# A mixture layer sorted by expert: 35 blocks of 128 slots in place of nine passes over all tokens

**Trace summary.** The page is one execution under the profiler, slowest core; times in us unless marked ns, Lnnn a source line. Parts: engine busy times, 40 slices in busy tenths (PEclk is TensorE's granted clock), DMA queues, the critical chain, the costliest instruction groups (busy, mean ns, idle before and its releaser), DMA issues. The chain is left out here.

```text
span 6779.0 us, 132296 instructions
## 1 busy us (share of the span) xinstructions
PE 5818.9 (86%) x50712; PEld 4021.4 (59%) x50712; DVE 4641.6 (68%) x9319; ACT 3247.7 (48%) x6074; POOL 1946.2 (29%) x1429
## 2 busy tenths in 40 slices
PE   2888988896699999789995999999999758888887
PEld 1777777773477777654443444444444537777776
DVE  6888888873477777623335877777777438777774
ACT  0666666663355555422222444444444215555552
POOL 4676666650222222100000111111111013333330
PEclk6999999997799999899997999999999869999998
DMA  4555555540666666300001000000000048788780
GB/s 108 126 124 122 122 120 124 124 109 20 117 133 132 132 131 129 59 26 17 26 9 27 14 19 14 16 16 14 19 14 9 4 90 149 140 147 148 147 143 12
DMA packets 359115, 534.19 MB, mean 79 GB/s; under 512 B 113540, under 2 KB 240768, under 8 KB 358192
## 3 DMA queue, kind: packets, MB, share of 16 engines
q1 hardware_dynamic: 358528, 526.39, 37.7%
HBM read 408.78 MB, written 117.47 MB: 78 GB/s over the span
## 5 line engine op out<-in xcount | busy, mean ns | idle before, releaser
L635 DVE CUSTOM_DVE_ANT_0 attn_logits<-attn_scores,attn_shift 112x750 f32<-112x750 f32 x1024 | 943.2, 930 | 466.5 <-PE attn_scores L452 465.6
L555 ACT ACTIVATE attn_probs_t<-attn_pt 125x448 f32<-125x448 f32 x1536 | 831.3, 542 | 786.3 <-PE attn_pt L467 766.1
L467 PEld LDWEIGHTS attn_pt<-ident,attn_logits 112*125 112x125 f32 x6144 | 868.4, 191 | 222.7 <-issue 80.2
L467 PE MATMUL attn_pt<-ident,attn_logits 112*125 112x112 f32 x6144 | 928.0, 274 | 68.3 <-DVE attn_logits L649 42.1
L2024 PE MATMUL attn2k_pk<-attn_wk,attn2k_cn_t 128*125 128x512 f32 x1536 | 738.1, 602 | 42.8 <-ACT attn2k_cn_t L2095 40.0
L2035 PE MATMUL attn2k_pg<-attn2k_kn,attn2k_cn 125*128 125x512 f32 x1536 | 725.0, 594 | 5.4 <-ACT attn2k_gram L2103 3.2
L2190 DVE TENSOR_REDUCE attn2k_ss<-attn2k_sq 125x16 f32<-125x1024 f32 x384 | 467.0, 1216 | 256.9 <-ACT attn2k_sq L2132 256.8
L389 POOL CAST attn_k_parts<-xn_t 128x500 bf16<-128x500 f32 x192 | 199.3, 1038 | 1406.4 <-DVE xn_t L605 1406.3
L1141 ACT ACTIVATE attn_probs_t<-attn_pt 125x448 f32<-125x448 f32 x768 | 414.9, 540 | 306.3 <-PE attn_pt L1029 304.0
L2132 ACT ACTIVATE attn2k_sq<-attn2k_pk 125x1024 f32<-125x1024 f32 x384 | 391.9, 1021 | 325.1 <-PE attn2k_pk L2024 324.9
L452 PE MATMUL attn_scores<-attn_k_packed,attn_q_blocks 96*112 96x375 bf16 x2048 | 523.6, 338 | 20.1 <-POOL attn_q_blocks L379 13.5
(11 more groups left out here) (304 smaller groups left out, 11284.1 us busy)
## 6 DMA issues: line engine op xcount, KB each, us to landing
attn_k_packed<-k_scratch SPq DMA_DIRECT2D x384, 375.0 KB, 5.9
attn_k_packed<-k_scratch SPq DMA_DIRECT2D x384, 187.5 KB, 3.9
k_scratch<-attn_k_parts SPq DMA_DIRECT2D x64, 1125.0 KB, 7.4
attn_ctx_t<-in_ctx_t SPq DMA_DIRECT2D x64, 750.0 KB, 7.3
k_scratch<-attn_k_parts SPq DMA_DIRECT2D x96, 375.0 KB, 4.6
attn_ctx_t<-in_ctx_t SPq DMA_DIRECT2D x96, 250.0 KB, 5.3
attn2k_ctx<-in_ctx SPq DMA_DIRECT2D x32, 750.0 KB
attn_mask_in<-in_mask SPq DMA_DIRECT2D x192, 109.4 KB
```

What stands on the lines that cost most here:

```text
L467: last = pe.transpose(pt[(3 * at + t) % 2][0:KC, (c % 4) * PAIR:(c % 4 + 1) * PAIR], logits[:, at % 3, c * KC:(c + 1) * KC], g.ident[0:PAI ...
L555: act.activation(probs_t[0:KC, p // 4, 4 * t:4 * t + 4, (p % 4) * PAIR:(p % 4 + 1) * PAIR], pt[(3 * at + t) % 2][0:KC, 0:QUAD].rearrange(" ...
L635: dve.tensor_tensor_reduce(out=logits[:, at % 3, cols].rearrange("p (b k) -> p b k", b=2), in0=scores[h][0:PAIR, :, 0:QTR], in1=shift[:, n ...
```

**Starting point.**

| what | us |
|---|---|
| median of three runs (6773.36 to 6797.97) | 6783.69 |
| the profiled execution's own time | 6781.02 |
| its span in the trace | 6779.0 |
| PE busy in the span | 5818.9 (86%) |
| DVE busy | 4641.6 (68%) |
| ACT busy | 3247.7 (48%) |
| POOL busy | 1946.2 (29%) |

**Computes.**

```python
def _L1_ffn_ref(hidden_states, gate_weight, shared_gate_up, shared_down, experts_gate_up, experts_down):
    E, TOPK, I = 8, 2, 938
    def _swiglu(x, gate_up, down):
        h = jnp.einsum('bsd,fd->bsf', x, gate_up)
        g, u = jnp.split(h, 2, axis=-1)
        return jnp.einsum('bsi,di->bsd', jax.nn.silu(g) * u, down)
    x = hidden_states
    out = _swiglu(x, shared_gate_up, shared_down)
    logits = jnp.einsum('bsd,ed->bse', x, gate_weight)
    probs = jax.nn.softmax(logits.astype(jnp.float32), axis=-1)
    top_p, sel = jax.lax.top_k(probs, TOPK)
    top_p = top_p / (jnp.sum(top_p, axis=-1, keepdims=True) + 1e-08)
    cw = jnp.sum(top_p[..., None] * jax.nn.one_hot(sel, E, dtype=top_p.dtype), axis=2)
    for e in range(E):
        out = out + cw[..., e:e + 1] * _swiglu(x, experts_gate_up[e], experts_down[e])
    return out
...
    x = x + jnp.tanh(g_ffn[1]) * _L1_ffn_ref(_layernorm(x, axis=-1), ...)
```

**Patch.** The layer no longer computes every expert for every token. `sort_tokens` computes the two experts of each token and gives each (token, expert) pair a slot, sorted by expert, each expert's slots starting on a block of 128; 35 blocks hold every possible split. All weights of the 9 experts lie in on-chip memory at once, chunks padded to 8 x 118. Rows of the normalized tokens, kept by the normalization in `g.rows`, are scattered to the slots in DRAM by 32 indirect transfers; blocks are read four at a time, turned, and computed with their expert's weights, the up weights copied to `up_now`, the down weights addressed by a register. The results go to DRAM and are gathered back by 32 indirect transfers. The shared expert's 16 tiles run half ahead of the blocks and half behind them. The last step adds into `g.x` with the gate, so the next normalization gets no `gate`. The removed lines of `ffn1` stand above in the kernel before.

```diff
--- before.py
+++ after.py
-def norm(nc, g, name, gate=None, out=None, twice=None, only_y=None):
+def norm(nc, g, name, gate=None, out=None, twice=None, only_y=None, rows=None):
-        xn = r.sb("xn", [PAIR, TILES, D])
+        xn = rows if rows is not None else r.sb("xn", [PAIR, TILES, D])
...
+BLK = 128
+NB = (2 * T - E) // BLK + E
+FULL1 = F1C * F1K
+STEPS1 = T // BLK
+def sort_tokens(nc, g, a, o):
+    r = scope(nc, "sort")
     with r.ctx:
...
+                sp.dma_start(wr[:], a["router1"]).then_inc(loaded, 16)
+                sp.dma_start(order[:], a["c_order"].partition_broadcast(PAIR)).then_inc(loaded, 16)
+                sp.dma_start(earlier[:], a["c_earlier"]).then_inc(loaded, 16)
+                sp.dma_start(steps_at[:], a["c_steps"].partition_broadcast(PAIR)).then_inc(loaded, 16)
+                sp.dma_start(before[:].rearrange("p e f -> p (e f)"),
+                             a["c_before"].partition_broadcast(PAIR)).then_inc(loaded, 16)
+                sp.dma_start(blocks_at[:], a["c_blocks"].partition_broadcast(1)).then_inc(loaded, 16)
+                sp.dma_start(o.up[:, E, :], a["shared_up_t"]).then_inc(o.shared_in, 16)
+                sp.dma_start(o.down[:, E, :, :], a["shared_down_t"]).then_inc(o.shared_in, 16)
+                sp.wait_ge(zeros_ready, 1)
+                for b in range(0, NB, 4):
+                    n = min(4, NB - b)
+                    sp.dma_start(o.slots_in[b * BLK:(b + n) * BLK, :].rearrange("(b p) d -> p b d", p=BLK),
+                                 zeros[:, 0:n, :]).then_inc(o.slots_zeroed, 16)
+                for e in range(E):
+                    sp.dma_start(o.up[:, e, :], a["experts_up_t"][e]).then_inc(o.experts_in, 16)
+                    sp.dma_start(o.down[:, e, :, :], a["experts_down_t"][e]).then_inc(o.experts_in, 16)
+                sp.wait_ge(o.slots_zeroed, 16 * ((NB + 3) // 4))
+            @block.gpsimd
+            def _(pool):
+                pool.memset(zeros[:], 0.0).then_inc(zeros_ready, 1)
             @block.tensor
             def _(pe):
...
+                pe.wait_ge(loaded, 96)
+                for t in range(TILES):
+                    last = pe.matmul(pl[0:PAIR, t, :], g.xn_t[:, t * PAIR:(t + 1) * PAIR], wr[:],
+                                     start=True, stop=True)
+                last.then_inc(logits_ready, 1)
+                pe.wait_ge(hot_ready, 1)
+                flat = hot[:].rearrange("p t e -> p (t e)")
+                pe.matmul(ptotal[0:PAIR].rearrange("p t e -> p (t e)"), ones[:], flat,
+                          start=True, stop=True).then_inc(rank_ready, 1)
+                pe.matmul(prank[0:PAIR].rearrange("p t e -> p (t e)"), earlier[:], flat,
+                          start=True, stop=True).then_inc(rank_ready, 1)
             @block.scalar
             def _(act):
...
+                act.wait_ge(arg_ready, 1)
+                act.activation(p[:], p[:], ACT.Exp).then_inc(exp_ready, 1)
+            @block.vector
+            def _(dve):
...
+                do(dve.tensor_tensor(t1[:], t1[:], prank[0:PAIR, :, :], ALU.add))
+                for one_hot, s, n in ((hot1, s1, 0), (hot2, s2, 1)):
+                    do(dve.tensor_tensor(p[:], one_hot[:], t1[:], ALU.mult))
+                    do(dve.tensor_reduce(s[:], p[:], AX.X, ALU.add))
+                    do(dve.tensor_copy(o.slot[:, n, :], s[:]))
...
+def ffn1(nc, g, a):
+    r = scope(nc, "ffn1")
+    with r.ctx:
+        o = Names()
+        o.up, o.down = r.sb("up", [D, E + 1, 2 * FULL1]), r.sb("down", [F1C, E + 1, F1K, D])
+        o.weight, o.slot = r.sb("weight", [PAIR, 2, TILES]), r.sb("slot", [PAIR, 2, TILES], I32)
+        o.expert = r.sb("expert", [1, NB], I32)
+        o.slots_in = nc.dram_tensor("slots_in", (NB * BLK, D), F32, kind="Internal").ap()
+        slots_out = nc.dram_tensor("slots_out", (NB * BLK, D), F32, kind="Internal").ap()
+        o.shared_in, o.experts_in, o.slots_zeroed = (r.sem(n) for n in ("shared_in", "experts_in", "slots_zeroed"))
+        sort_tokens(nc, g, a, o)
...
+        up_now = r.sb("up_now", [D, 2, 2 * FULL1])
+        total, back = r.sb("total", [PAIR, TILES, D]), r.sb("back", [PAIR, 2, TILES, D])
...
+        half = TILES // 2
+        units = [("tile", t) for t in range(half)] + [("block", b) for b in range(NB)] + \
+            [("tile", t) for t in range(half, TILES)]
+        N = 2 * len(units)
+        quads = (NB + 3) // 4
+        size = lambda c: min(4, NB - 4 * c)
+        width = lambda u: PAIR if units[u][0] == "tile" else BLK
+        stored = lambda s: 16 * len(range(s, NB, 4))
+        with nc.Block() as block:
+            @block.sync
+            def _(sp):
+                def load(c):
+                    if c == 0:
+                        sp.wait_ge(scattered, 16 * 2 * TILES)
+                    wait(sp, turned, c - 2)
+                    sp.dma_start(rows_in[:, c % 3, 0:size(c), :],
+                                 o.slots_in[4 * c * BLK:(4 * c + size(c)) * BLK, :].rearrange(
+                                     "(b p) d -> p b d", p=BLK)).then_inc(block_in[c % 3], 16)
+                load(0)
+                load(1)
+                for b in range(NB):
+                    if b % 4 == 0 and b // 4 + 2 < quads:
+                        load(b // 4 + 2)
+                    sp.wait_ge(taken, half + b + 1)
+                    sp.dma_start(slots_out[b * BLK:(b + 1) * BLK, :], rows_out[:, b % 4, :]).then_inc(
+                        block_out[b % 4], 16)
             @block.gpsimd
             def _(pool):
...
+                for t in range(TILES):
+                    for n in (0, 1):
+                        pool.indirect_dma_start(
+                            o.slots_in, bass.IndirectOffsetOnAxis(o.slot[:, n, t:t + 1], 0),
+                            g.rows[:, t, :], None).then_inc(scattered, 16)
+                for s in range(4):
+                    pool.wait_ge(block_out[s], stored(s))
+                for t in range(TILES):
+                    for n in (0, 1):
+                        pool.indirect_dma_start(
+                            back[:, n, t, :], None, slots_out,
+                            bass.IndirectOffsetOnAxis(o.slot[:, n, t:t + 1], 0)).then_inc(gathered[t // 4], 16)
+            @block.tensor
+            def _(pe):
+                chosen = {}
+                def turn(c):
+                    pe.wait_ge(block_in[c % 3], 16 * (c // 3 + 1))
+                    wait(pe, rows_ready, c)
+                    for i in range(size(c)):
+                        last = pe.transpose(pt[:, i * BLK:(i + 1) * BLK], rows_in[:, c % 3, i, :], g.ident[:])
+                    last.then_inc(turned, 1)
+                def up(i):
+                    u, part = divmod(i, 2)
+                    kind, n = units[u]
+                    w = width(u)
+                    if kind == "tile":
+                        src = g.xn_t[:, n * PAIR:(n + 1) * PAIR]
+                    else:
+                        src = rows_t[:, n // 4 % 2, n % 4 * BLK:(n % 4 + 1) * BLK]
+                        if part == 0:
+                            if n == 0:
+                                pe.wait_ge(o.experts_in, 16 * 2 * E)
+                                turn(0)
+                            if n % 4 == 1 and n // 4 + 1 < quads:
+                                turn(n // 4 + 1)
+                            if n % 4 == 0:
+                                pe.wait_ge(rows_ready, n // 4 + 1)
+                            chosen[n] = pe.value_load(o.expert[0:1, n:n + 1], min_val=0, max_val=E - 1)
+                            pe.wait_ge(chosen_up, n + 1)
+                    w_up = o.up[:, E, :] if kind == "tile" else up_now[:, n % 2, :]
+                    wait(pe, h_ready, i - 1)
+                    for k in range(4):
+                        for bank, at in ((pg, 0), (pu, FULL1)):
+                            at += (4 * part + k) * F1C
+                            last = pe.matmul(bank[i % 2][0:F1C, k * w:(k + 1) * w], w_up[:, at:at + F1C], src,
+                                             start=True, stop=True)
+                    last.then_inc(up_ready, 1)
+                def down(i):
+                    u, part = divmod(i, 2)
+                    w = width(u)
+                    kind, n = units[u]
+                    w_down = lambda k: o.down[:, E, k, :] if kind == "tile" else \
+                        o.down[:].rearrange("p e k d -> p (e k d)")[:, bass.ds(chosen[n] * (F1K * D) + k * D, D)]
+                    pe.wait_ge(h_ready, i + 1)
+                    if part == 0:
+                        wait(pe, taken, u - 1)
+                    for k in range(4):
+                        last = pe.matmul(py[u % 2][0:w, 0:D], h[:, i % 2, k * w:(k + 1) * w],
+                                         w_down(4 * part + k), start=(part == 0 and k == 0),
+                                         stop=(part == 1 and k == 3))
+                    last.then_inc(down_ready, 1)
```

(168 more changed lines are left out.)

19 lines of the change are left out of this document (4 added, 15 removed).

**Effect.** The edit saved 4.0% of the run time.

| what | before | after |
|---|---|---|
| median, us | 6778.97 (6773.36 to 6797.97, 4 runs) | 6514.01 (6504.37 to 6515.96, 4 runs) |
| ratio, 95% interval | | 0.9602 (0.9579 to 0.9624) |
| span of the profiled execution, us | 6779.0 | 6502.6 |
| PE busy, us (share) | 5818.9 (86%) | 5404.3 (83%) |

The kernel became 265 us faster. The first view is the windows of the kernel after, which answers the earlier trace rows: stretch, us, then busy time (instructions) of PE, PEld, DVE, ACT and POOL, the granted clock, the DMA share and GB/s.

The account below looks back on a forecast made before the run. TensorE's 864 products of 448 columns were taken to bound the layer; 25 + 30 + 65 + 245 + 65 + 5 - 7 = 428 us would replace 717, 289 us less, giving 6495 us, range 6400 to 6620.

Parts of the forecast that it names:

- the sum of 428 us for the new layer: Layer from the logits' start: 25 + 30 + 65 + 245 + 65 + 5 - 7 = 428 us for 717.
- A block at 7.0 us, 245 us for 35: Expert blocks on TensorE: 24 products at 0.281 us, 6.7 us, with the transpose 7.0; 35 blocks 245 us.
- VectorE stays behind TensorE, at 4.0 us a block: In each block: weight copy 2.6 us plus two products 1.4 us, 4.0 us, so VectorE stays behind TensorE.
- SyncE holds the sort for 30 us while it issues the experts' loads: End of the sort: SyncE must first issue all experts' loads, held up by a full queue; 30 us, an estimate.
- Scatters and gathers set the two groups of tiles, at 65 us each: Around the blocks: 32 scatters, later 32 gathers, 2 us each, 65 us per group, outlasting 47 us of shared tiles.
- Sums at the end of 5 us: End of the layer: the final sums add 5 us.
- The sort at 25 us, and 7 us off the next normalization: Sort, logits' 6.14 us and a VectorE chain: some 25 us in all; next normalization loses its transposes, minus 7 us.
- The clock: Scatter phase: TensorE, no longer being fed, may lower its clock for a while; no size given.
- The two things feared: Serial indirect transfers at 5.9 us (250 us more), register loads stretching blocks to 9.5 us (90 more): 6835 us; slower 0.03.

**Why the prediction was right, and where its steps missed.**

The time was forecast at 6495 us with 6400 to 6620 us, and came out at 6514.01 us, 265 us less than before. The main cause of the outcome is the one forecast: TensorE bounded the layer, and the sorted form makes far fewer products. Shown by count: with 91 useless blocks added, so that the sorted layer had about as many units of work as the nine passes over 16 tiles (142 for 144, a unit being the 24 products of one tile or block), the kernel took 6994.12 us, 480.1 us more and 219 us above the 6775.17 us of the kernel before, with TensorE busy for 660.00 of 660.00 us among the blocks. Those units have 11% more columns than the nine passes; with as many, at 5.28 us a block, the kernel would still be some 145 us above the one before, an estimate. But that the sum of 428 us for the new layer came within 21 us of the measured 449 us (455.1 us to the last sum, less the 5.9 us by which the next normalization begins sooner behind it) is luck, as errors of opposite sign offset each other:

- **A block at 7.0 us, 245 us for 35.** Mis-sized: 188.4 us, 5.28 us for most blocks. The price was scaled from the spreading of the weights, 0.246 us for a product of 112 columns. In the blocks a product of 128 columns takes 0.22 us, at a granted clock of 1.00 and with nothing to wait for. The spreading ran its first 6 us at a mean granted clock of 0.55; the rest of it, at 1.00, had a product every 0.22 us too (226 instructions, two a product, in 25 us). So the price held some of the lower clock, and scaling it by 128/112 was not borne out. This is the largest error, 57 us too dear.
- **VectorE stays behind TensorE, at 4.0 us a block.** Right, and with more room: 2.5 us a block beside 5.28 us on TensorE. Its copy of the weights (1888 columns) took 1.144 us where 2.6 us were scaled from a product of two tensors, 0.621 us for 448 columns. The Trainium skill, "VectorE: DVE Perf Modes", section "Mode 2×_2P — use both read ports for one tensor", says that a copy can use both read ports for its one tensor and give two results per cycle, and that a product of two tensors cannot. The trace fits that: 0.61 ns per column for the copy, 1.34 ns for the product of 512 columns (0.688 us). The product also reads one of its tensors from PSUM, so the pair does not show the reason by itself.
- **SyncE holds the sort for 30 us while it issues the experts' loads.** The wait was foreseen, its size was not: 74.6 us from the sort's last step to the first product. All 16 loads, 8 of 944 KB and 8 of 472 KB, had to be issued before the sort could end, and from the third expert on the two issues for one took about 12 us together. With the loads issued behind the sort the kernel took 6471.14 us, 43 us less; some 31 us came back as a wait for the first block's rows, queued behind the loads.
- **Scatters and gathers set the two groups of tiles, at 65 us each, and outlast tiles that run freely at 47 us.** This step failed in its mechanism. The transfers needed only 1.245 us each, 40 us a group, less than forecast; the tiles alone need 40 us a group (8 at 5.04 us). Run together the two groups took 81.1 and 79.0 us, because the indirect transfers stalled TensorE, ScalarE and VectorE: the overlap was not there. With plain transfers of as many rows from GpSimd too, in the order of the tokens, the kernel took 6434.99 us and TensorE ran without the stall; with plain ones from SyncE, 6445.44 us. With the indirect ones spaced at 2.40 us, the tiles ran at full speed and the kernel took 6518.03 us, as it then waited for the transfers.
- **Sums at the end of 5 us.** Mis-sized: 12.1 us, for 32 small sums and four additions one after another on VectorE.
- **The sort at 25 us, and 7 us off the next normalization.** Near: 19.8 us and 5.9 us.
- **The clock.** It fell, as forecast: the granted clock was 0.50, the level of 1.2 GHz, in the empty stretch, and 0.56 in the scatter phase, where TensorE was busy for 6.59 of 35 us. Its other level is 2.4 GHz; the tiles' products stand 0.40 us apart right after the idle time and 0.21 us later.

The two things feared did not come: indirect transfers of 5.9 us each (1.245 us), and blocks stretched to 9.5 us by loading the expert's number into registers (5.28 us for most).

So of the 385 us that the products should have saved (653.5 us before, 269 us for the blocks at 188.4 us and the tiles at 40 us a group), about 57 us went to the longer wait ahead of the first product and 79 us to the stall; the spreading that is gone gave 31.5 us back.

What stays open is why the engines' instructions start so late beside indirect transfers. The records give "issue", and a backlog would fit: TensorE stalls from some 7 to 11 us behind the start of the first transfer until some 5 to 7 us behind that of the last, and no longer when the transfers are spaced. The Trainium skill, "Runtime: NRT & Kernel Launch", section "Instruction fetch mechanics", says that each engine's sequencer fetches its instructions through a DMA queue of its own. No run here shows whether that fetching is what is held up; in the 35 us of the first stall the trace records no packet on the instruction queues, which would fit fetches that are held up as well as engines that need none.

**What to carry to other kernels.**

Work laid beside a transfer counts as hidden only where a trace shows it running there: here 40 us of tiles and 40 us of indirect transfers took 80 us together, and the idle time had no data for a releaser, only "issue". Transfers that an engine must issue ahead of a common barrier, and that nothing before it needs, belong behind it (43 us here); what then queues behind them comes late in its turn (31 us here). A sum of estimates that lands near the time can hide errors of 57 and 45 us in opposite directions; hold each term against its own stretch of the new trace.

**What the runs showed of the hardware.**

- Indirect transfers of 112 rows of 512 bytes, issued every 1.245 us, left TensorE busy for 6.59 of 35 us beside them; as many rows in plain transfers every 0.52 us left it busy for 41.93 of 42 us, and indirect ones every 2.40 us left the tiles at their full speed.
- In float32 a product of 128 columns took 0.22 us in a steady row at a clock of 1.00, with its weight loads wholly beside it.
